# Attention kernel on one core: the second additive unit alternates with rows of heads, and three PSUM banks are given out by a table

**Trace summary.** The page is one execution under the profiler, slowest core; times in us unless marked ns, Lnnn a source line. Parts: engine busy times, 40 slices in busy tenths (PEclk is TensorE's granted clock), DMA queues, the critical chain, the costliest instruction groups (busy, mean ns, idle before and its releaser), DMA issues.

```text
span 5712.2 us, 132229 instructions
## 1 busy us (share of the span) xinstructions
PE 5265.8 (92%) x52922; PEld 4508.6 (79%) x52922; DVE 4372.0 (77%) x7325; ACT 3731.8 (65%) x5501; POOL 1942.3 (34%) x1724
## 2 busy tenths in 40 slices
PE   8499999999999899999999999999999999999966
PEld 6388787888878788887878878787888878788755
DVE  5677678778787877778787787878788787877866
ACT  3266557676676757667576666767576675767665
POOL 3400025133341523325241343415233252413466
PEclk9799999999999999999999999999999999999988
DMA  5200000000000000000000000000000000000000
GB/s 177 61 16 11 18 9 9 9 14 14 9 9 11 17 12 7 9 18 12 15 5 10 17 14 9 9 11 16 11 9 9 18 12 15 5 9 18 13 1 5
DMA packets 138241, 95.95 MB, mean 17 GB/s; under 512 B 96032, under 2 KB 115104, under 8 KB 137632
## 3 DMA queue, kind: packets, MB, share of 16 engines
q1 hardware_dynamic: 137632, 87.49, 6.1%
HBM read 35.55 MB, written 8.91 MB: 8 GB/s over the span
## 4 chain that ended last, share of the span: by engine, by line
PE 67%; issue 12%; DVE 6%; POOLq 6%; DVEq 2%; ACT 2%; POOL 1%; DMA 0%; SPq 0%; ACTq 0%
PE po L1067 22%; PE tp L1042 22%; PE pss L1030 9%; PE pss L1031 9%; POOLq L257 6%; DVE pt L1333 3%; DVE rows L1321 2%; PE px L988 2%; DVEq L257 1%; PE px L1055 1%; PE px L1005 1%; ACT rows L1234 1%; PE px L969 1%; PE px L1015 0%; POOL shut L866 0%
## 5 line engine op out<-in xcount | busy, mean ns | idle before, releaser
L1042 PE MATMUL tp<-ident,rows 128*128 128x128 f32 x14336 | 1948.1, 278 | 234.5 <-DVE pt L1333 193.3
L1333 DVE COPY pt<-tp 128x512 f32<-128x512 f32 x2048 | 1332.8, 686 | 921.1 <-PE tp L1042 912.1
L1234 ACT ACTIVATE rows<-rows,nm 128x2048 f32<-128x2048 f32 x896 | 1795.0, 2003 | 323.3 <-DVE nm L1321 321.2
L1042 PEld LDWEIGHTS tp<-ident,rows 128*128 128x128 f32 x14336 | 1600.9, 141 | 476.8 <-issue 308.2
L1067 PE MATMUL po<-pt,hn 128*64 128x128 f32 x28672 | 1782.8, 278 | 37.5 <-ACT ot L1195 36.3
L1067 PEld LDWEIGHTS po<-pt,hn 128*64 128x64 f32 x28672 | 1568.5, 138 | 192.4 <-issue 191.7
L1186 ACT COPY pt<-tp 128x512 f32<-128x512 f32 x1536 | 837.9, 589 | 769.7 <-PE tp L1042 760.9
L869 POOL TENSOR_TENSOR rows<-sr,mask 128x2048 f32<-128x2048 f32 x256 | 1048.7, 4098 | 514.7 <-PE tp L1042 508.4
L1030 PE MATMUL pss<-ha 128*128 128x512 f32 x2560 | 1062.9, 415 | 13.1 <-DMA ha<-hb 12.0
L1031 PE MATMUL pss<-ha,hb 128*128 128x512 f32 x2560 | 1009.5, 394 | 0.0
L1321 DVE CUSTOM_DVE_ANT_0 rows<-pss,mask,nm 128x1024 f32<-128x1024 f32 x640 | 821.7, 1284 | 88.2 <-issue 3.5
(11 more groups left out here) (108 smaller groups left out, 3220.6 us busy)
## 6 DMA issues: line engine op xcount, KB each, us to landing
hb<-ha SPq DMA_DIRECT2D x164, 128.0 KB, 2.3
ha<-hb SPq DMA_DIRECT2D x164, 128.0 KB, 2.3
adjb<-in_adj SPq DMA_DIRECT2D x32, 512.0 KB, 5.6
xin<-x SPq DMA_DIRECT2D x36, 128.0 KB, 2.5
xb<-in_x SPq DMA_DIRECT2D x16, 256.0 KB, 3.0
x<-t SPq DMA_DIRECT2D x16, 256.0 KB, 2.4
xb<-x SPq DMA_DIRECT2D x8, 512.0 KB, 4.0
out<-xb SPq DMA_DIRECT2D x32, 128.0 KB, 1.9
```

Source lines behind the costliest of these rows:

```text
L1042: last = nc.tensor.transpose(tp[q % 2][:, r * P:(r + 1) * P], rows[:, row.slot, jb * P:(jb + 1) * P], ident[:])
L1234: nc.scalar.activation(rows[:, row.slot, :], rows[:, row.slot, :], ACT.Exp, scale=-1.0, bias=nm[:, row.place, 1:2], accum_out=rs[:, row.pl ...
L1333: nc.vector.tensor_copy(pt[:, CH * q:CH * (q + 1), row.k % SLOTS, :], tp[q % 2][:].rearrange("p (j n) -> p j n", n=P)).then_inc(pt_dve, 1)
```

**Timings so far.**

| what | value |
|---|---|
| time, median of 3 | 5713.18 us |
| the profiled execution: its time, its span | 5713.95 us, 5712.2 us |
| TensorE matmul (PE) busy | 5265.8 us (92%), 52922 instructions |
| VectorE (DVE) busy | 4372.0 us (77%) |
| ScalarE (ACT) busy | 3731.8 us (65%) |
| GpSimd (POOL) busy | 1942.3 us (34%) |
| chain that ended last, by engine | PE 67%, issue 12%, DVE 6%, POOLq 6% |

**Task.**

```python
def _gat_layer(h, mask, b):                       # 4 heads, then GAT2 on cat
    scores = jnp.einsum('...nd,...md->...nm', h, h)
    scores = jnp.where(mask, scores, NEG)
    attn = jax.nn.softmax(scores, axis=-1)
    return jnp.einsum('...nm,...md->...nd', attn, h) + b
...
h = jnp.einsum('bnc,hdc->bhnd', x, Wh)
out_h = _gat_layer(h, mask[None, None], bh[None, :, None, :])
z = jax.nn.leaky_relu(cat, negative_slope=0.2)
h2 = jnp.einsum('bnk,dk->bnd', z, Wo)
out2 = _gat_layer(h2, mask[None], bo)
...
e = left[:, :, None] + right[:, None, :]          # ADD1 (slope 0.01), ADD2 (slope 0.2)
e = jnp.where(e >= 0, e, LEAKY_SLOPE * e)
att = jnp.where(mask[None, :, :], e, NEG_INF)
att = jax.nn.softmax(att, axis=-1)
out = jnp.matmul(att, Xw)
```

**Patch.** The loop's order is new: ADD2 alternates pair by pair with the rest of the heads, and the first eight rows of head 0 of the following batch are brought into the turn before to fill it up (EARLY). The loop is seven segments of its own, and the last, with no batch to follow, has three pairs of ADD2 set between heads, five pairs behind them, and no head 0 to prepare; the prologue holds the eight early rows of head 0 and has a gap of 3 empty places for 8. The tiles tp and px become a ring of three banks; a table worked out when the program is built (place_in_banks) gives each group of four transposes and each side product its bank, and TensorE waits for the copy that last read that bank. A finished pair is turned back one step later, and the sums of a head's pair go directly into zt, where GpSimd scales them in place, not through ot.

```diff
@@ -46,11 +46,15 @@
 SLOPES = {ADD1: 0.01, ADD2: 0.2}
 CH = NB // NC
 AHEAD = 8
-TAIL = 8
-GAP = 8
-END_GAP = 9
+TAIL = 9
+EARLY = 8
+PLACES = 8
+GAP = 3
+END_GAP = 10
 SLOTS = 4
 RING = 4
+BANKS = 3
+SIDE = ("xn", "xt", "proj", "hn", "h", "r")
 PROJ = {GAT2: 0, 0: 1, 1: 0, 2: 1, 3: 0}
 
 
...
@@ -113,7 +117,31 @@
         self.steps = range(self.first, len(self.rows) + (0 if ahead else TAIL))
         for step, name, unit, c in tasks:
             self.tasks.setdefault(step, []).append((name, unit, c))
-        assert all(k == "before" or int(k) in self.steps for k in self.tasks), self.tasks.keys()
+        assert all(int(k) in self.steps for k in self.tasks), self.tasks.keys()
+        self.bank = {}
+
+    def uses(self):
+
+        for s in self.steps:
+            row, turned = self.row(s), self.row(s - 2)
+            yield None, (1900 if row and row.gat else 0), 0
+            for key in self.side_uses(s):
+                yield key, 600, 1300
+            for q in (0, 1):
+                if turned:
+                    yield ("turn", turned.k, q), 440, 900
+            yield None, 1950 * bool(self.odd(s - 3) or self.odd(s - 4)), 0
+            if self.back(s):
+                yield ("back", self.back(s).pair), 150, 2600
+            for key in self.side_uses(s + 0.5):
+                yield key, 600, 2600
+            for q in (2, 3):
+                if turned:
+                    yield ("turn", turned.k, q), 440, 1100
+
+    def side_uses(self, key):
+
+        return [task for task in self.tasks.get(key, []) if task[0] in SIDE]
 
     def tasks_at(self, step):
...
     def back(self, step):
-        return self.odd(step - 5)
+        return self.odd(step - 6)
 
     def finished(self, step):
-        return self.odd(step - 6)
+        return self.odd(step - 7)
 
...
@@ -159,9 +183,9 @@
 
 def prologue():
 
-    order = [pair for u, hn in ((0, 1), (1, 2), (2, 1), (3, 2)) for pair in pairs_of(u, hn)] + [None] * GAP
-    tasks = [("before", "xn", 0, c) for c in range(NC)]
-    tasks += [("before", name, 0, g) for g in range(2) for name in ("proj", "low", "hn")]
+    order = [pair for u, hn in ((0, 1), (1, 2), (2, 1), (3, 2)) for pair in pairs_of(u, hn)]
+    order += pairs_of(0, 1)[:EARLY // 2] + [None] * GAP
+    tasks = []
     for u in range(H - 1):
         for g in range(2):
             first = NB * u + 5 + 4 * g
@@ -169,8 +193,14 @@
     tasks += next_head(NB * (H - 1))
     end = NB * H
     tasks += [(end, "proj", GAT2, 0), (end + 1, "low", GAT2, 0), (end + 4, "hn", GAT2, 0)]
-    tasks += [(end + GAP - 1, name, GAT2, 1) for name in ("proj", "low", "hn")]
+    tasks += [(end + EARLY, "proj", GAT2, 1), (end + EARLY + 1, "low", GAT2, 1), (end + EARLY + 1, "hn", GAT2, 1)]
     return Segment(order, False, True, tasks)
+
+
+def start():
+
+    tasks = [(0, "xn", 0, c) for c in range(NC)]
+    return Segment([], False, False, tasks + [(0, name, 0, g) for g in range(2) for name in ("proj", "low", "hn")])
 
 
...
@@ -182,33 +212,41 @@
     return tasks
 
 
-def loop_order():
-
-    heads = [pair for u, hn in ((0, 1), (1, 2), (2, 1), (3, 2)) for pair in pairs_of(u, hn)]
-    first, second = pairs_of(ADD1, 0), pairs_of(ADD2, 0)
-    turns_about = [pair for both in zip(first, heads[8:16]) for pair in both]
-    return pairs_of(GAT2, 2) + heads[0:8] + turns_about + heads[16:24] + second[0:1] + heads[24:28] + second[1:2] \
-        + heads[28:32] + second[2:8]
-
-
-def main_loop():
-
-    order = loop_order()
+def taking_turns(first, second):
+
+    return [pair for both in zip(first, second) for pair in both]
+
+
+def loop_order(last_turn):
+
+    heads = pairs_of(0, 1)[EARLY // 2:] + [pair for u, hn in ((1, 2), (2, 1), (3, 2)) for pair in pairs_of(u, hn)]
+    following = pairs_of(0, 1)[:EARLY // 2]
+    order = pairs_of(GAT2, 2) + heads[0:8] + taking_turns(pairs_of(ADD1, 0), heads[8:16]) + heads[16:22]
+    second, heads = pairs_of(ADD2, 0), heads[22:]
+    if last_turn:
+        return order + [pair for i in range(3) for pair in [second[i]] + heads[2 * i:2 * i + 2]] + second[3:]
+    return order + taking_turns(second, heads + following) + following[len(second) - len(heads):]
+
+
+def main_loop(last_turn):
+
+    order = loop_order(last_turn)
     tasks = []
     for c in range(NC):
         n = CH * c
-        tasks += [(10 + n, "la", GAT2, c), (11 + n, "lb", GAT2, c), (13 + n, "lc", GAT2, c), (14 + n, "ld", GAT2, c)]
-        tasks += [(15.5 + n, "xt", ADD1, c), (16 + n, "h", ADD1, c), (17 + n, "r", ADD1, c)]
+        tasks += [(11 + n, "la", GAT2, c), (12 + n, "lb", GAT2, c), (14 + n, "lc", GAT2, c), (15 + n, "ld", GAT2, c)]
+        tasks += [(16.5 + n, "xt", ADD1, c), (17 + n, "h", ADD1, c), (18 + n, "r", ADD1, c)]
         for unit in (ADD1, ADD2):
             end = at(order, unit, n + CH - 1)
-            tasks += [(end + 7, "ra", unit, c), (end + 8, "rb", unit, c)]
-        xt = (65.5, 67.5, 69.5, 71.5)[c]
+            tasks += [(end + 8, "ra", unit, c), (min(end + 9, 2 * len(order) + AHEAD - 1), "rb", unit, c)]
+        xt = (65.5, 68.5, 70.5, 72.5)[c]
         tasks += [(xt, "xt", ADD2, c), (xt + 0.5, "h", ADD2, c), (xt + 1.5, "r", ADD2, c)]
-    for unit, firsts in ((1, (21, 27)), (2, (46, 54)), (3, (74, 77))):
+    for unit, firsts in ((1, (17, 20)), (2, (34, 42)), (3, (54, 62))):
         for g in range(2):
             at_g = firsts[g]
             tasks += [(at_g, "proj", unit, g), (at_g + 1, "low", unit, g), (at_g + 2, "hn", unit, g)]
-    tasks += next_head(80)
+    if not last_turn:
+        tasks += next_head(80)
     last = at(order, H - 1, NB - 1)
     tasks += [(last + 1, "proj", GAT2, 0), (last + 2, "low", GAT2, 0), (last + 5, "hn", GAT2, 0)]
...
+def place_in_banks(segments):
+
+    now, free = 0, [0] * BANKS
+    for segment in segments:
+        for key, taken, held in segment.uses():
+            if key is None:
+                now += taken
+                continue
+            bank = free.index(min(free))
+            now = max(now, free[bank]) + taken
+            free[bank] = now + held
+            assert key not in segment.bank
+            segment.bank[key] = bank
+
+
+START, PROLOGUE, EPILOGUE = start(), prologue(), epilogue()
+TURNS = [main_loop(False) for _ in range(B - 2)] + [main_loop(True)]
+RUNS = [START, PROLOGUE] + TURNS + [EPILOGUE]
+place_in_banks(RUNS)
 
 
 class Count:
@@ -246,10 +302,8 @@
 
 def run_segments(run):
 
-    run(PROLOGUE)
-    for _ in range(B - 1):
-        run(LOOP)
-    run(EPILOGUE)
+    for segment in RUNS:
+        run(segment)
 
 
...
@@ -672,9 +726,8 @@
         wa = y[D:P, 4:5, :]
 
         pss = ctx.enter_context(nc.psum_tensor("pss", [P, N], F32))
-        tp = [ctx.enter_context(nc.psum_tensor(f"tp{i}", [P, BANK], F32)) for i in range(2)]
+        ring = [ctx.enter_context(nc.psum_tensor(f"ring{i}", [P, BANK], F32)) for i in range(BANKS)]
         po = ctx.enter_context(nc.psum_tensor("po", [P, BANK], F32))
-        px = ctx.enter_context(nc.psum_tensor("px", [P, BANK], F32))
 
         const_in = sem("const_in")
...
@@ -879,7 +935,7 @@
                 wait(copied_c, copied_c.n + p + 1)
                 if unit < H:
                     dst = zt[:, unit, row.t // 2, :]
-                    nc.gpsimd.tensor_tensor(dst, ot[:], ob[:].rearrange("p r n -> p (r n)"), ALU.mult)
+                    nc.gpsimd.tensor_tensor(dst, dst, ob[:].rearrange("p r n -> p (r n)"), ALU.mult)
                     drain_link(pool)
                     nc.gpsimd.tensor_scalar(dst, dst, bhs[:, unit:unit + 1], None, ALU.add).then_inc(out_done, 1)
...
@@ -943,34 +999,41 @@
                 count = copied[row.copier[q]]
                 wait(count, count.n + row.count[q] + 1)
 
-            def px_free():
-                if px_copied[0] is not None:
-                    wait(px_copied[0])
-
-            def px_used(count):
+            def take(*key):
+
+                used[0] = where[0].bank[key]
+                if freed[used[0]]:
+                    pe.wait_ge(*freed[used[0]])
+                return ring[used[0]]
+
+            def give(count, n):
+
+                freed[used[0]] = count.sem, n
+
+            def handed(count):
                 count.n += 1
-                px_copied[0] = count
+                give(count, count.n)
 
             def run_task(name, unit, c):
                 cols = slice(c * BANK, (c + 1) * BANK)
...
@@ -1033,15 +1096,14 @@
 
             def turn(row, q):
 
-                if q >= 2:
-                    wait_copy(row, q - 2)
-                elif row.before:
-                    wait_copy(row.before, q + 2)
+                tile = take("turn", row.k, q)
                 for r in range(CH):
                     jb = CH * q + r
-                    last = nc.tensor.transpose(tp[q % 2][:, r * P:(r + 1) * P],
+                    last = nc.tensor.transpose(tile[:, r * P:(r + 1) * P],
                                                rows[:, row.slot, jb * P:(jb + 1) * P], ident[:])
                 last.then_inc(tr_ready, 1)
```

(84 more changed lines are left out.)

10 lines of the change are left out of this document (5 added, 5 removed).

**Forecast.** TensorE was taken to bound the loop, with 34.2 us idle a turn to win from. Six turns give 145 us, the last turn 8, the prologue 8: 161 in sum, so 5552 us, range 5480 to 5640.

**After the run.** Change in run time: -0.25%.

| kernel | median us | runs |
|---|---|---|
| before | 5711.0 | 10 |
| changed | 5694.9 | 10 |

The ratio is 0.9975, 95% interval 0.9966 to 0.9985: the change is worth 16 us, where 161 were forecast, and the time lies above the stated range of 5480 to 5640.

What follows compares the result with a forecast made beforehand.

Steps and rivals of the forecast that it cites:

- What bounds the loop: Loop turns: TensorE bounds them, busy 633.8 of 668 us; the change can win there only its 34.2 us idle.
- the prologue and the last turn: Last turn without idle preparation gives 8 us; early rows filling part of the prologue's gap give 8 more.
- The third bank: Transposes in the loop: half of 24.6 us idle waiting for VectorE's copies goes, leaving 12 to 14 us idle.
- The step that failed: Loop turns: 25 us idle with ADD2 spread, 12 to 14 with the third bank; a turn about 644, 24 less.
- spreading ADD2: Where ADD2 stood alone: GpSimd's row hides behind heads, 12.7 us idle there, 25 in all; stretched busy time shrinks.
- The slower side that it named: Shared banks: each of 448 pairs turned back delays transposes 0.5 us, 224 us in all, giving 5776 us; slower 0.06.

**Why the prediction was wrong.**

The change was to give 161 us and gave 16 (5711.0 to 5694.9). The main cause is two new stalls: in the changed kernel more of VectorE's operations with two SBUF inputs meet GpSimd's 4.1 us additions and last until these end (8.3 us a turn), and one row waits for transfers that it does not need (6.2 us a turn). Together they take back 14.5 of the 15.6 us a turn that the change is worth without them.

**What bounds the loop.** It said that TensorE does, with some 34 us idle in a turn of 668. The trace fits that: before and after the change TensorE is busy 635 to 636 us a turn. The time did fall, but by 0.25%; within 2% this counts as the same, to which it gave a chance of 0.03. Of the 16 us that it gave to the prologue and the last turn, the two profiled runs show 11, more than the 7 us of the six turns before.

**The third bank.** It said that half of the 24.6 us a turn in which transposes wait for VectorE's copies would go. At the transposes more did: 24.3 became 7.7. But 10.2 us of waits for the same copies came up before side products, so 17.9 us were left. What it is worth in time: with GpSimd's long additions cut to 128 columns, before and after (work left out), banks by the table, zt written directly and the later step took 6.9 us off a turn in the old order (665.2 to 658.3).

**The step that failed.** The sum said that after the change only the stretches where additive rows alternate with heads would have idle time, 12.7 us each, and that the third bank would leave 12 to 14 us of this, so that a turn becomes 24 us shorter; it took waits away from those of the old turn and let none be added. Measured in one turn were 11.5 us idle in the stretch with ADD1 and 15.7 in that with ADD2, 27.2 for 12 to 14, and six turns became 1.1 us shorter each (667.9 to 666.8). The change without its two new stalls takes 15.6 off: with GpSimd's additions cut to 128 columns and GAT2's first group put behind the first row of head 0, a turn takes 649.6 us, against 665.2 for the kernel before with the same cut. The stalls give 14.5 back:

- 8.3 us a turn by VectorE behind GpSimd. A subtraction with two SBUF inputs lasts 4.46 us for 0.69, since it starts just after a 4.1 us addition on GpSimd began, and six operations on zt last 0.8 to 2.9 us for 0.42, where the old turn had one of 2.9; TensorE then stands up to 5.8 us for a bank that VectorE has not copied, and goes on at a granted clock of 0.56. The additions cost 11.0 us a turn after the change and 2.6 before (cut against full; 8.3 is the difference before rounding). Cutting them brought the changed kernel from 5694.9 to 5617.0 us, the kernel before only from 5714.8 to 5696.0. Only groups of rows with a held operation, or right behind one, became shorter by it. The Trainium skill, SBUF — State Buffer, section "Who interferes with whom", says that a DVE instruction with two SBUF inputs contends with a GpSimd instruction that reads SBUF, and in its section "Summary: rules for kernel authors" that the second to issue blocks until the first is finished. The trace agrees: subtraction and addition overlap, and the subtraction ends 0.55 us after the addition, the zt operations 0.28 us.
- 6.2 us a turn by a wait that counts too much (5.2 with full sums). The first row of head 0 of the following batch waits for all transfers of projected halves asked for so far, GAT2's just issued ones among them: 4.7 us idle, then dot products 0.43 us apart instead of 0.23. With GAT2's first group behind that row the changed kernel took 5658.3 us instead of 5694.9. Moving the group also changes its place; that a narrower wait alone would give the same was not tried.

**The rest of the miss.** Without the stalls 15.6 us of the 24 are left, so both terms were also too large. For the third bank the sum had 12 us a turn, and 6.9 were measured: undisturbed groups of four rows only went from 20.8 to 20.6 us, since TensorE is busy 19.8 of them anyway; more lies at the side products, whose groups differ both ways, by up to 3 us. For spreading ADD2 it had the other 12: some 9 of idle time, 34 less 25, and 3 of busy time that was to shrink. The 9 do not follow from its own rows. Alternating ADD2 was to turn 10.9 us idle into 12.7, no gain; the 9 came from putting the other 10.6 us of the old turn's idle time (34.2 less 12.7 and 10.9) at nothing without a reason. In the changed kernel's turn 3.3 us were left outside the two stretches, so most of this did go. TensorE's busy time did not shrink (635.1 to 635.8 us). The 83 us that it took for ADD2 alone also hold rows of heads: the lone rows take 69 us a turn, 12 of them idle.

What spreading can be worth is estimated from the groups: four lone additive rows took 20.8 us, and two additive with two head rows take 20.6 to 20.8 us, against 22.7 for four undisturbed GAT2 rows. So an additive row costs 5.2 us alone and (20.6 - 11.3) / 2 = 4.6 beside heads: 0.6 us for each of twelve rows is 7 us a turn. With the additions short the new order gave 2.5 us a turn with its stall behind the transfers, and 8.7 without it.

**The slower side that it named.** Side products were to hold up transposes through the shared banks, for 0.5 us at each pair turned back. No such loss is seen: with the banks kept apart as before, in the new order, the kernel was slower, 5773.6 us, and the group with the held subtraction took 27.3 us all the same. What did make a kernel slower was another thing: the old order with the table and the later step took 5754.3 us, with two subtractions a turn held behind GpSimd, and with GpSimd's additions cut it was faster than the kernel before with the same cut, 5642.4 against 5696.0. So neither half of the change is good or bad by itself; each moved VectorE's two-input operations against GpSimd's additions. That the collisions depend on where they fall is shown by head 3's products: moved out of the additive rows, they left no subtraction over 1 us and the kernel took 5667.7 us.

**What to carry to other kernels.**

Before work is interleaved more closely, list which VectorE instructions have two SBUF inputs and which GpSimd instructions are long, and see in the trace whether they can meet in the new order; each meeting of the subtraction cost 5 us here. Such a meeting does not show as a wait of VectorE: look for an instruction whose longest time is far above its median, and count how many are. When rows are moved ahead of a side product, check what their wait counts: a semaphore shared by all transfers makes a row wait for ones it does not read. A forecast that only subtracts idle time is an upper bound; price the group of rows in its new company (20.6 us for four) rather than by the busy time of one engine.

**What the runs showed of the hardware.**

- VectorE's instructions with a PSUM input were never held in the changed kernel: of its 1792 score operations of 1024 columns with one SBUF input 445 began during one of these additions, and none lasted over 1.29 us; of 2048 copies from PSUM 354 did, and none lasted over 0.69 us.
- A held operation ended at a fixed time after the addition, wherever in it it had begun: the 42 operations on zt (128 x 256) began 1.5 to 3.6 us into an addition and ended 0.28 to 0.29 us after it, the seven subtractions (64 x 512) 0.55 us after it.
- The hold has a back side: the addition on GpSimd that began during the first subtraction lasted 4.40 us for 4.10.
- A pause of TensorE costs more than its length: after 5.8 us idle a granted clock of 0.56 was seen in the next 4 us, and after the 4.7 us wait one of 0.50, which is 1.2 GHz, in the next 3.8 us, with eight dot products 0.43 us apart instead of 0.23.
